# Bias adds and row copies moved from VectorE to GpSimd, in a fused transformer stack of interleaved streams

**Trace summary.** How to read it: one execution, slowest core, us unless ns; L and a number is a source line. 1 busy time by engine, 2 the same in 40 slices (tenths; PEclk the granted TensorE clock), 3 DMA queues, 4 the chain that set the end, 5 groups by cost and what they waited for, 6 DMA issues and landing times.

```text
span 2524.0 us, 49969 instructions
## 1 busy us (share of the span) xinstructions
PE 1853.8 (73%) x19185; PEld 1133.2 (45%) x19185; DVE 1595.8 (63%) x2771; ACT 1388.5 (55%) x1959; POOL 681.1 (27%) x836
## 2 busy tenths in 40 slices
PE   4637577878787787878687787878687775676555
PEld 2324334545455454535455354535455344443434
DVE  5446657586766857586766857586766853564333
ACT  3516466657575655657475655667475653464333
POOL 1100014142332414142322414142322414232331
PEclk8869798989899998989898998989898997788878
DMA  4000000000000000000000000000000000000000
GB/s 118 1 5 1 1 5 1 2 1 2 10 2 1 1 11 2 2 1 2 10 2 1 1 11 2 2 1 2 11 2 1 1 5 1 1 1 5 1 1 5
DMA packets 20875, 14.77 MB, mean 6 GB/s; under 512 B 6819, under 2 KB 19469, under 8 KB 20621
## 3 DMA queue, kind: packets, MB, share of 16 engines
q1 hardware_dynamic: 20621, 11.32, 1.6%
HBM read 9.21 MB, written 2.10 MB: 4 GB/s over the span
## 4 chain that ended last, share of the span: by engine, by line
PE 49%; DVE 22%; issue 9%; ACT 9%; DVEq 7%; ACTq 2%; POOL 1%; POOLq 1%; DMA 0%; SPq 0%
PE ring L1085 11%; PE ring L1162 7%; DVE neg_max L904 6%; PE ring L1370 4%; ACT fbig L591 4%; PE ring L1293 3%; PE ring L1147 3%; DVEq L996 3%; PE ring L1334 3%; PE ring L1296 3%; PE ring L1350 3%; PE ring L1136 3%; DVE lneg L1009 2%; DVE bbig L998 2%; PE ring L1251 2%
## 5 line engine op out<-in xcount | busy, mean ns | idle before, releaser
L591 ACT ACTIVATE fbig<-ring 128x1024 f32<-128x1024 f32 (+2 forms) x640 | 684.4, 1114 | 170.7 <-PE ring L1085 81.7
L904 DVE TENSOR_REDUCE neg_max<-ring 128x2 f32<-128x1024 f32 x512 | 606.4, 1218 | 200.0 <-PE ring L1126 119.2
L547 POOL TENSOR_TENSOR lrn<-lss,neg_half 128x16 f32<-128x16 f32 x64 | 196.2, 3066 | 454.7 <-DVE lss L989 450.0
L591 ACT ACTIVATE bbig<-ring 128x1024 f32<-128x1024 f32 x192 | 190.0, 1025 | 185.4 <-PE ring L1085 121.0
L1136 PE MATMUL ring<-fbig 59*128 59x512 bf16 (+1 forms) x1024 | 210.5, 428 | 89.9 <-ACT fbig L591 54.6
L1085 PE MATMUL ring<-ident,bbig 128*128 128x128 f32 x585 | 121.5, 372 | 201.3 <-DVE bbig L998 173.3
L1162 PE MATMUL ring<-fbig,v_all 128*32 128x256 f32 x4096 | 253.6, 389 | 9.4 <-ACT fbig L591 7.4
L1147 PE MATMUL ring<-fbig 59*128 59x512 bf16 (+1 forms) x1024 | 195.3, 399 | 63.1 <-DVE neg_max L904 28.7
L591 ACT ACTIVATE lprob<-ring,lneg 128x128 f32<-128x128 f32 x512 | 139.0, 383 | 162.9 <-DVE lneg L1009 162.8
L551 POOL TENSOR_TENSOR bbig<-bbig,rot_s 128x256 f32<-128x256 f32 x256 | 199.9, 811 | 0.0
L493 POOL TENSOR_TENSOR rstd<-mv,neg_half 128x4 f32<-128x4 f32 x48 | 54.8, 1142 | 532.4 <-DVE mv L802 532.4
(11 more groups left out here) (163 smaller groups left out, 3462.2 us busy)
## 6 DMA issues: line engine op xcount, KB each, us to landing
x_next<-in_x SPq DMA_DIRECT2D x8, 256.0 KB, 3.7
out<-yb SPq DMA_DIRECT2D x8, 256.0 KB, 2.8
wl_qkv<-in_wl_qkv SPq DMA_DIRECT2D x1, 1536.0 KB
w<-in_w SPq DMA_DIRECT2D x1, 682.0 KB
rot_c<-in_rot_c SPq DMA_DIRECT2D x2, 256.0 KB
rot_s<-in_rot_s SPq DMA_DIRECT2D x2, 256.0 KB
wl_o<-in_wl_o SPq DMA_DIRECT2D x2, 256.0 KB
fbig<-in_alibi_b SPq DMA_DIRECT2D x1, 256.0 KB, 5.6
```

What stands on the lines that cost most here:

```text
L547: G.tensor_tensor(lrn[:, t, :], lss[:, t, :], neg_half[:, 0:16], ALU.pow).then_inc(lrn_ready, 1)
L591: return nc.scalar.activation(dst, src, func, **k)
L904: release(V.tensor_reduce(neg_max[:, g, t, 2 * pr:2 * pr + 2], take(a, "s1", *i)[:].rearrange("p (m s) -> p m s", m=2), op=ALU.max, axis=A ...
```

**Starting point.**

| | before |
|---|---|
| median of 3 runs | 2535.13 us (2530.96 to 2535.36) |
| profiled execution: its time, span | 2525.76 us, 2524.0 us |
| TensorE, matmuls busy | 1853.8 us (73%) |
| VectorE busy | 1595.8 us (63%) |
| ScalarE busy | 1388.5 us (55%) |
| GpSimd busy | 681.1 us (27%) |
| mean granted TensorE clock | 0.875 of full speed |
| chain of waits, by engine | TensorE 49%, VectorE 22%, issue 9%, ScalarE 9% |

**Computes.**

```
a = attention(x, W_qkv0, b_qkv0) @ W_out.T + b_out     # first attention, output bias
x = layernorm(x + a)
x = layernorm(x + fp4_ffn(x))                          # "x_mid" in the kernel
a = attention(x, W_qkv1, b_qkv1) @ W_proj.T + b_proj   # second attention, output bias
x = layernorm(x + a)
y = x
for l in range(2):                                     # local layers
    y = y + local_attention(shift(y), wqkv[l]) @ wo[l]
    h = layernorm(shift(y)) * lg[l] + lb[l]
    u, g = split(h @ w1[l] + b1[l])
    y = y + (u * gelu(g)) @ w2[l] + b2[l]
x = layernorm(x + y)
```

**Patch.** GpSimd adds the attention's output bias to the residual rows once those have been transposed, at the step of the first maxima, and VectorE waits for that before it adds the projection. GpSimd adds the foot's bias `b2` behind its own rsqrt, and VectorE waits for it before it adds the `w2` product. GpSimd makes the copies `x <- x_mid` and `xb <- x`, as an add of a zero tile. Four semaphores are added. The strings of digits are new; the steps are the same in number, and no stream's own steps change places.

```diff
-ORDER = ("0002000220000000200020020000220320203200302000000000200000033300020003000000002000300030003000000300"
...
+ORDER = ("0002000220000000020002020000203020000200200003000232020030003002000030000000003002300030003000300003"
...
-LAST_ORDER = ("2222222322233222333232333334333344444444222222232222332233233233333433334444444444")
+LAST_ORDER = ("2222222222323323233232333334333344444444222222232222332233233233333433334444444444")
@@ GpSimd, attend
+                if a == 1:
+                    yield (a, "xT")
+                    pool.wait_ge(x_mid_ready, n + 1)
+                    if seg is not SECOND:
+                        pool.wait_ge(filled, seg.filled(("l", 0, "xT"), turn))
+                    G.tensor_tensor(x[:], x_mid, zeros[:, 0:T].unsqueeze(2).broadcast_to([P, T, D]), ALU.add)
+                    pool.drain().then_inc(x_attn_ready, 1)
                 for g in range(QUADS):
                     yield (a, "mT", g)
+                    if g == 0:
+
+                        pool.wait_ge(filled, seg.filled((a, "xT"), turn))
+                        io = (x_next, x)[a]
+                        G.tensor_tensor(io[:], io[:], bo[:, a, :].unsqueeze(1).broadcast_to([P, T, D]), ALU.add)
+                        pool.drain().then_inc(biased_ready, 1)
@@ GpSimd, heads
+                yield ("l", 0, "xT")
+                pool.wait_ge(x_local_ready, n + 1)
+                pool.wait_ge(xb_free, n + 1)
+                G.tensor_tensor(xb[:], x[:], zeros[:, 0:T].unsqueeze(2).broadcast_to([P, T, D]), ALU.add)
+                pool.drain().then_inc(xb_ready, 1)
@@ GpSimd, foot
                     yield ("l", l, "hB")
                     rsqrt(1, n * 3 + 1 + l)
+                    G.tensor_tensor(yb[:], yb[:], b2[:, l, :].unsqueeze(1).broadcast_to([P, T, D]), ALU.add)
+                    pool.drain().then_inc(yb_biased, 1)
@@ VectorE, attend
-                yield (a, "xT")
-                if a == 1:
-                    if seg is not SECOND:
-                        dve.wait_ge(filled, seg.filled(("l", 0, "xT"), turn))
-                    V.tensor_copy(x[:], x_mid)
-                    dve.drain().then_inc(x_attn_ready, 1)
...
                 o = take(a, "proj")[:, 0:S].rearrange("p (t d) -> p t d", t=T)
+                dve.wait_ge(biased_ready, k + 1)
                 release(V.tensor_tensor(io[:], o, io[:], ALU.add), a, "proj")
-                dve.drain()
-                V.tensor_tensor(io[:], io[:], bo[:, a, :].unsqueeze(1).broadcast_to([P, T, D]), ALU.add)
                 dve.drain()
                 moments(0, io)
@@ VectorE, ffn
                 yield ("f", "q1", 0)
+                if seg is not FIRST:
+
+                    dve.wait_ge(x_attn_ready, n)
@@ VectorE, head
-                if l == 0:
-
-                    V.tensor_copy(xb[:], x[:])
@@ VectorE, foot_layer
                     if l == i == 0:
                         dve.wait_ge(out_done, 16 * n + 16)
+                        dve.wait_ge(xb_ready, n + 1)
...
                 moments(1, hn)
-
-                V.tensor_tensor(yb[:], yb[:], b2[:, l, :].unsqueeze(1).broadcast_to([P, T, D]), ALU.add)
                 yield (*L, "norm")
...
                 yield (*L, "w2")
+                dve.wait_ge(yb_biased, n * 2 + l + 1)
@@ VectorE, foot
                 V.tensor_tensor(yb[:], yb[:], xb[:], ALU.add)
-                dve.drain()
+                dve.drain().then_inc(xb_free, 1)
```

More of the change, by code:

```diff
@@ L59 @@
          "11111111111111")
-ORDER = ("0002000220000000200020020000220320203200302000000000200000033300020003000000002000300030003000000300"
-         "0300400330003000300404000440440011400401200121200000002002000120001102032002010020003200103000200301"
-         "200030300200000030000002003100030103300034303000300300041400004001000410040040404404")
-LAST_ORDER = ("2222222322233222333232333334333344444444222222232222332233233233333433334444444444")
+ORDER = ("0002000220000000020002020000203020000200200003000232020030003002000030000000003002300030003000300003"
+         "0000433000300030000404000400444014000400212200000001200011200200101102032000201020320320100000002003"
+         "000330200003020033000310003010034003300000300130000000401400040001041000044004004404")
+LAST_ORDER = ("2222222222323323233232333334333344444444222222232222332233233233333433334444444444")
 LOCAL_FRONT = [("qk", 0), ("qk", 1), ("ro", 0), ("rT", 0), ("v", 0), ("qk", 2), ("ro", 1), ("rT", 1), ("qk", 3), ("ro", 2), ("rT", 2),
@@ L336, in build @@
         clear_ready = sem("clear_ready")
+        biased_ready = sem("biased_ready")
+        xb_free = sem("xb_free")
+        xb_ready = sem("xb_ready")
+        yb_biased = sem("yb_biased")
         fq_s = sem("fq_s")
@@ L838, in _ @@
             dve.sem_inc(out_done, 16)
+            dve.sem_inc(xb_free, 1)
             def weights():
```

**Forecast.** VectorE and TensorE were taken to alternate on the chain, so only removed VectorE instructions that something waits for count: 6 us bias add, 4.4 us copy, 2 us the rest, about 12 us off 2535, giving 2523 us (2507 to 2542).

**Effect.** The kernel now needs 1.5% less time.

The changed kernel took 2494.46 us (median of 4 runs, 2493.65 to 2495.58) against 2533.05 us for the kernel before (4 runs, 2529.66 to 2535.36): a ratio of 0.9849, 95% interval 0.9832 to 0.9866, so 38.6 us less. One turn of the main loop went from 283.4 to 276.5 us (means of four turns in the profiled executions). The kernel before was profiled in one of its faster runs, 2525.8 us; of the 32.2 us between the two profiled spans, 27.6 us lie in those four turns.

A forecast was written before the change was run, and what follows sets the result against it.

The forecast's parts named there:

- The copy into x: TensorE waits for it at the second attention's start: 0.43 us and its drain, about 0.55 us, 8 times, 4.4 us.
- The new order is worth a few us either way: Order strings of the streams: a few us faster or slower, said not to be readable from the profile.
- The bias add of the second attention, 6 us: After its projection, ahead of the moments and local layers' input: on the chain each turn, about 0.75 us, 8 times.
- all bias adds and the other copy together: Second attention's bias add 6 us; first attention's, the foot's and the copy into xb, in VectorE's waiting time, 2 us together.
- GpSimd's idle time would take the work: GpSimd: 48 operations of about 1.06 us, some 51 us, fit into the 73% of the span it idles.
- The way to a slower kernel: GpSimd copies into x late, second attention starts 1 or 2 us later, 8 turns: about 2545 us; slower has chance 0.15.

**Why the prediction was wrong.**

The direction was right; the size was not: 12 us less were forecast (2523 us, 2507 to 2542), and 38.6 us less came (2494.5 us).

**The main cause of the outcome.** The moves pay only together with the new order. With all moves and the old order the kernel took 2534.6 us against 2531.8 us before, with the new order and no moves 2516.8 us, with both 2494.5 us: the moves are worth 22 us in the new order and nothing in the old. Two steps carry this. The copy into x, for which TensorE waits at the start of the second attention, left VectorE's queue; with it alone put back there the kernel took 2512.7 us, 18.2 us more. And the FP4 rounding, four VectorE operations, no longer stands ahead of what TensorE needs next; with it alone put back the kernel took 2514.0 us, 19.5 us more. Beside them stands the new order in the middle of the second attention: with its 70 steps alone put back the kernel took 2508.0 us, 13.5 us more. These costs overlap and do not add up to 38.6 us.

In the profiles TensorE's wait for that copy fell from 27.8 to 4.7 us, its waits for the row maxima that VectorE takes of the attention scores fell from 61.0 to 28.0 us, and its wait for VectorE's last w1 product (the foot's `w1` result times its GELU, needed by the `w2` products) stayed low, 9.2 and 7.6 us. These waits mark where the change acts; they are not its size, for all waits of TensorE together fell by 29.0 us, from 656.0 to 627.0 us.

**The copy was sized by its own duration.** The forecast gave it 0.43 us and a drain, 8 times, 4.4 us. The row of the trace that it leaned on showed a wait of 3.28 us ahead of the transposes, and the copy was paid for by where it stood in VectorE's queue, behind bias add, moments, w1 products and normalise. With the full change and only this copy put back on VectorE the kernel took 2512.7 us: 18.2 us, four times the forecast. This is the term that was mis-sized most.

**"The new order is worth a few us either way."** This step failed twice. The order alone was worth 15 us, and it decides whether the moves pay. With the old order the wait for the copy fell by 16.4 us and the wait for the last w1 product grew by 16.7 us, since VectorE took the FP4 rounding first. With the full change and only that rounding step put back the kernel took 2514.0 us, and that wait came to 20.9 us instead of 7.6 us. With the 70 steps in the middle of the second attention put back (2508.0 us) the row maxima were waited for 58.3 us instead of 28.0 us; but the wait for the local layers' rotated q and k fell from 157.6 to 123.8 us there, so that the row maxima are the cause of the 13.5 us is not shown.

**The bias add of the second attention, 6 us.** It was taken to be on the path because the chain of waits went through it. The time behind it, from the second attention's last transposes to the next turn's first, did not shorten: 8.7 us before and 8.8 us with all moves and the old order (means of five turns). The trace shows why. What releases the next turn's first transposes, by its row in the timeline, is VectorE's add of the foot's `w2` product, and that had to wait for TensorE with or without the bias add:

```profile
927.68 2.92 PE L1377 MATMUL ring<-w,bbig 128*128 128x128 f32 x24 [0.80 <-DVEq L1049]
...
930.75 0.69 DVE L1051 TENSOR_TENSOR yb<-ring,yb 128x512 f32<-128x512 f32 x1
```

Before, the `w2` products end at 930.60 by the profile and VectorE begins the add at 930.75, so that at most 0.15 us a turn was to be had there, not 0.75 us. Nor was the local layers' input late: VectorE's normalise of it ended at 934.89 and TensorE came to its transposes at 938.00, without a wait. In the kernel after, VectorE stands idle ahead of this add:

```profile
926.03 0.69 DVE L1069 TENSOR_TENSOR yb<-ring,yb 128x512 f32<-128x512 f32 x1 [0.33 <-PE ring L1395]
```

For all bias adds and the other copy together there remain 22.3 - 18.2 = 4 us of the moves' worth, with about 2 us of noise; they were not run by themselves.

**GpSimd's idle time would take the work.** Right: the adds took 1.27 us and the copies 1.04 us (1.06 us was assumed). The way to a slower kernel, that the copy into x comes late behind other work of GpSimd, came true in a small part: GpSimd makes the copy right behind a reciprocal root of the first attention. With the old order TensorE still waited some 1.1 us for it in each of six turns, a third of the 3.28 us before; with the new order it did not wait for it in any turn of the loop.

**What stays open.** With all moves and the old order, but the 36 steps at the start of the second attention as in the new order, the kernel still took 2533.9 us, although all its waits are 17 us less than with the old order throughout. TensorE's matmuls were busy 1870.9 us there against 1858.0 us. The granted clock was a little lower in all ten runs (0.865 to 0.870 against 0.871 to 0.873); whether that is all of it was not settled. Nor was what part the clock has in the gain: over the whole span it was no higher after (0.870) than before (0.875), but between the first attention's last transposes and the second's first it was 1.00 after and 0.83 before, and the matmuls there were busy 5.89 us after and 7.40 us before, in a stretch that became 4.1 us shorter. Which of the 70 steps in the middle matter, and what the new order in the rest of the strings is worth, was not tried singly.

**What to carry to other kernels.**

An instruction that others wait for costs its place in its engine's queue, not its duration: price a move by the wait that ends on it, here 3.28 us for a copy of 0.43 us, and take that for the most that it can give. Then ask what the consumer's next operand stands behind: time won at one handover, from the last transposes of one stream to the first of the next, is lost again if the same engine has unrelated work queued ahead of the next one, so a move and the order of the streams must be changed together and judged together. And a handover measured between two marks can shrink only because work went across a mark, so put the step back alone before it is called a gain.

**What the runs showed of the hardware.**

VectorE's normalise became slower beside GpSimd. In the timeline after, its four instructions began 0.06 us after GpSimd's copy and took 1.83 us; with the copy back on VectorE they took 1.11 us. In groups by line of the kernel after (count, busy us, mean ns, idle), the three groups that run beside a GpSimd add or copy, `yb` and `x_next` beside a copy and `bbig` beside the foot's bias add:

```profile
L831 DVE TENSOR_SCALAR bbig<-bbig,mv,rstd 128x128 f32<-128x128 f32 x64 | 32.9, 624 | 11.3 <-POOL rstd L497 11.3
...
L831 DVE TENSOR_SCALAR x_next<-x_next,mv,rstd 128x128 f32<-128x128 f32 x32 | 13.9, 493 | 9.1 <-POOL rstd L497 9.1
L831 DVE TENSOR_SCALAR yb<-yb,mv,rstd 128x128 f32<-128x128 f32 x32 | 13.8, 488 | 2.5 <-POOL rstd L497 2.3
```

Before, the same groups had means of 442, 340 and 342 ns. Together the three cost 12.2 + 5.0 + 4.9 = 22 us more of VectorE time, which is part of why VectorE is busier after losing work. The median of one instruction stayed at 334 to 336 ns in all three (341 ns before), and the longest took 1060 to 1300 ns: single instructions are held up, not all of them slowed. The Trainium skill, "SBUF — State Buffer", section "Who interferes with whom", says that VectorE and GpSimd share one pair of ports as an exclusive lock, that a `tensor_scalar` can need it, and that the second to start waits until the first is done. The trace agrees: the four took 0.72 us more beside a GpSimd copy of 1.04 us, and the longest instruction of that group took 1.06 us, about the length of the copy.
